# A transformer layer on one core: the order of its stages, planned at build time or written out

## The chip, the cores and the metric

The kernel runs on one core of a Trainium2 chip. The metric is the device time of one execution in microseconds (us), from the first to the last instruction, with the launch around it. Nothing else runs on the core.

## What is computed

One pre-norm transformer layer over x of shape (2, 1024, 128), float32. The attention part: layer norm, Q, K and V by 128x128 weights, 16 heads of 8 elements, a layer norm and a rotary turn of each head of Q and K, causal softmax attention, an output projection and the residual. The second part: layer norm, a softmax router over 16 experts in 4 groups (the best two of the best two groups), experts with 64 inner elements, a shared expert of 128, and the residual. Cut to what matters:

```python
q = layernorm(q, q_gamma, q_beta); k = layernorm(k, k_gamma, k_beta)
q = q * cos + rotate_half(q) * sin
k = k * cos + rotate_half(k) * sin
scores = scale * einsum('bhqd,bhkd->bhqk', q, k)
attn = softmax(where(mask, scores, -inf))
out = einsum('bhqk,bhkd->bhqd', attn, v)
x = x + out @ Wo.T + bo
...
weights, idx = _gate(xf, gate_w, gate_b)
combine = (one_hot(idx, E) * weights[..., None]).sum(1)
h = silu(einsum('td,edi->tei', xf, We1) + be1) * (einsum('td,edi->tei', xf, We3) + be3)
y = einsum('te,ted->td', combine, einsum('tei,eid->ted', h, We2) + be2)
z = silu(xf @ ws1 + bs1) * (xf @ ws3 + bs3) @ ws2 + bs2
x = x + y + z
```

## The kernel before, in words

The 2048 rows are worked in NX = 4 chunks x of 512 rows, two for each batch entry; the 16 heads in NG = 4 groups, so that there are 16 pairs a of chunk and head group (a = 4x + g). All work is cut into 1384 named stages, written here as kind.argument. Each stage runs on one engine, which works through its own stages in the order of one list, SCHEDULE; the semaphores between the engines are counted from that list, so any list that keeps what depends on what computes the same.

- *Preparation of a chunk x.* norm.x (VectorE), norm_apply.x (ScalarE, L978), xT.x (transposition on TensorE, L732), xT_read.x, four tiles qkv.t (TensorE) with qkv_read.t (ScalarE, L933 to L937), headsum.x (VectorE, L1168). The heads' layer norm and rotary turn are on VectorE for chunk 0 (headrstd, rope), and on GpSimd for the others: rstd_pool.x (15 instructions, L1051 to L1058), rope_pool.x (L587 to L593), rope_join.x (L600, L601). qkv_read of chunk x waits until the turn of chunk x-1 is done. Then qT.x, kT.x (transpositions), qT_lead, qT_rest, qT_low (three bfloat16 parts, on ScalarE, VectorE, GpSimd), and stack.x.w.i: six copies each by DMA from SP's queue (for the keys of chunk 0, stack_act, from ScalarE's queue, L625).
- *Maxima of a pair a.* max.a.u (TensorE, L761, L767) with maxred.a.u (VectorE, L1199): 6 units for the even chunks, 14 for the odd ones. Then mmin (VectorE), mneg (GpSimd), mturn (TensorE), mcopy (ScalarE), mrow (DMA), which put the negative maxima into the rows of the queries. The scores of a wait for mrow.a.
- *Attention in bursts s.* scores.s.i (TensorE, L791), exp.s.i (ScalarE, L917) into a ring of six buffers, mask.s.i (GpSimd, L1111) on the diagonal, pv.s (TensorE, L809). There are 80 bursts: three for each pair of an even chunk, seven for each of an odd one. After the last of a pair: leave (ScalarE), oT (TensorE), oT_read (VectorE).
- *After four pairs:* onT, proj, proj_read, norm2, norm2_apply, x2T, x2T_read, gate, gate_read, gate_exp, route1 to route3 (VectorE), cT (TensorE), cT_read (ScalarE, L1018), cstore (DMA) and cload (DMA, L689: the combine weights, spread over the partitions).
- *Experts, nine units n for a chunk:* moeV, moeU (TensorE, L844), moe_v (ScalarE), moe_t (ScalarE, two activations), moe_a (VectorE), moe_g (GpSimd), moe_h (GpSimd, L610; moe_h_dve on VectorE for chunk 3), which needs the loaded weights, moe_y (TensorE, L855; n = 1 adds a bias product, L859). Then y_leave, yturn, final, store.

Each product that another engine reads (a fill, 462 in all) has its PSUM bank or pair of banks; TensorE waits, before it fills a bank again, until the last fill's reader is done. Banks 0 to 5 serve in pairs for scores and maxima, 2 to 6 singly for the rest; bank 7 holds the probability products, bank 6 also the experts' sum.

The list itself comes from plan(), which runs on the host when the program is built. It holds for each stage what must be done before (needs) and an urgency (windows of numbers per chunk and pair), and runs a list schedule over a table of estimated lengths: at each moment each free engine takes the most urgent stage that is ready; a fill takes the first free bank. It returns the order and the banks.

Of the kernel before, what the change touches and what calls it, by code (L numbers as in the profile page):

```python
# [96 lines left out]
LENGTHS = {  # L97
    "pe": {"weights": 1.06, "weights2": .45, "xT": .5, "qkv": .65, "qT": .5, "kT": .5, "scores": .3, "mturn": .25,
           "pv": .96, "oT": .5, "onT": .5, "proj": .9, "x2T": .5, "gate": .95, "cT": .5, "moeU": .86, "moeV": .86,
           "moe_y": .86, "yturn": .5, "max": .25},  # L100
    "act": {"norm_apply": 1.55, "norm2_apply": 1.55, "weights_read": .4, "weights2_read": .2, "xT_read": .49,
            "qkv_read": .9, "qT_lead": .49, "kT_lead": .49, "exp": .93, "leave": .49, "onT_read": .49, "x2T_read": .49,
            "gate_exp": .2, "mcopy": .5, "cT_read": .49, "moe_v": .52, "moe_t": 1.1, "y_leave": .49, "stack_act": 2.0},
    "dve": {"norm": 3.8, "tables": 1.9, "consts": 1.5, "halved": .1, "headsum": 1.2, "headrstd": 3.65, "rope": 6.2,
            "qT_rest": 1.1, "kT_rest": 1.1, "maxred": .6, "oT_read": .55,
            "proj_read": .6, "norm2": 4.0, "gate_read": .45, "route1": 1.8, "route2": 3.25, "route3": 3.45, "mmin": .2,
            "moe_a": .6, "moe_h_dve": .62, "final": .65},
    "pool": {"ones": .3, "xbo": 1.25, "rstd_pool": 5.0, "rope_pool": 6.7, "rope_join": 4.3, "mneg": .5, "tables_pool": 2.8, "qT_low": 1.12, "kT_low": 1.12, "mask": .55,
             "moe_g": 1.15, "moe_h": 1.15},
    "sp": {"stack": 2.0, "mrow": 1.3, "cstore": .6, "cload": 1.3, "store": .6},  # L110
}
ENGINE = {kind: engine for engine, kinds in LENGTHS.items() for kind in kinds}
DMA_DONE = {"stack": 4.4, "stack_act": 4.4, "mrow": 2.6, "cstore": 2.3, "cload": 9.0,
            "store": 3.0}
# [12 lines left out]


def plan():

# [5 lines left out]
    burst_end = {s: max(n for n, (q, _) in enumerate(banks) if q == s) for s in range(len(bursts))}  # L140
# [1241 lines left out]
```

## Time and profile before

| | |
|---|---|
| median of 2 runs | 456.55 us (455.55 to 457.56) |
| the profiled execution's own time | 454.26 us |
| its span, first to last instruction | 452.5 us |
| mean granted TensorE clock | 0.917 of full |

The profile is of one execution. Busy times are sums over an engine's instructions, with matmul ends modelled; instructions of one engine overlap a little, so that the next may start before the last has ended. PE is TensorE, DVE VectorE, ACT ScalarE, POOL GpSimd; PEclk is the granted TensorE clock as a share of full speed. Times in the trace count from the start of the span; a stage is found in it by counting an engine's instructions along its part of the list.

### The profile page before, as it was taken

The numbers are of one execution on the slowest core, as the hardware profiler recorded it, in microseconds if no ns is written. First come the engines' busy times: TensorE is split into PE (matmuls) and PEld (weight loads), VectorE is DVE, ScalarE is ACT, GpSimd is POOL, SyncE is SP. The second block draws the span as 40 slices with busy tenths as digits, with TensorE's granted clock in tenths as the row PEclk, the third lists the DMA queues.
The fourth block names the chain that finished last, engine by engine and source line by source line (L and its number), as shares of the span: only waits on it lengthen the run. The fifth ranks groups of instructions, "written<-read, shape, count | busy, mean of one in ns | idle before, by whom it ended". The sixth has DMA issues, their size and how long they took to land.

```text
span 452.5 us, 6876 instructions
## 1 busy us (share of the span) xinstructions
PE 377.0 (83%) x2295; PEld 137.2 (30%) x2295; DVE 310.2 (69%) x622; ACT 270.0 (60%) x395; POOL 198.8 (44%) x294
## 2 busy tenths in 40 slices
...
GB/s 144 175 127 139 1 37 107 0 1 2 84 57 4 1 52 139 1 1 2 1 143 1 1 96 94 2 1 0 3 0 2 1 3 46 106 85 0 57 132 46
DMA packets 26036, 21.48 MB, mean 47 GB/s; under 512 B 8817, under 2 KB 21778, under 8 KB 25938
## 3 DMA queue, kind: packets, MB, share of 16 engines
...
## 4 chain that ended last, share of the span: by engine, by line
PE 49%; DVE 15%; ACT 10%; DMA 8%; issue 7%; POOL 7%; SPq 2%; ACTq 1%; POOLq 0%; DVEq 0%
PE psum L809 11%; PE psum L791 7%; PE psum L844 6%; PE psum L855 6%; PE psum L767 6%; DMA comb_b<-combine_scratch 5%; DVE mx_full L1199 5%; ACT probs L917 4%; PE psum L732 3%; PE psum L761 3%; DVE mx_diag L1199 3%; PE psum L741 1%; DMA xs<-in_x 1%; ACT sq L934 1%; PE psum L778 1%
## 5 line engine op out<-in xcount | busy, mean ns | idle before, releaser
L917 ACT ACTIVATE probs<-psum 128x1024 f32<-128x1024 f32 x144 | 140.7, 1027 | 23.1 <-PE psum L791 20.8
L1199 DVE TENSOR_REDUCE mx_diag<-psum 128x4 f32<-128x512 f32 (+2 forms) x96 | 97.3, 1042 | 41.0 <-PE psum L767 40.6
L1199 DVE TENSOR_REDUCE mx_full<-psum 128x2 f32<-128x1024 f32 x64 | 76.1, 1220 | 21.6 <-PE psum L767 21.3
L1111 POOL TENSOR_SCALAR_AFFINE_SELECT probs<-probs 128x256 f32<-128x256 f32 (+1 forms) x112 | 47.6, 442 | 90.0 <-ACT probs L917 87.6
L809 PE MATMUL psum<-probs,v_ones 128*9 128x512 f32 (+3 forms) x768 | 79.9, 506 | 6.0 <-POOL probs L1111 5.6
L844 PE MATMUL psum<-x2T,w 128*128 128x512 f32 x144 | 76.4, 635 | 6.0 <-ACT mv L954 2.7
L1121 POOL TENSOR_TENSOR mh<-mh,mv 128x512 f32<-128x512 f32 x36 | 45.6, 1269 | 73.1 <-DVE mv L1271 73.1
L767 PE MATMUL psum<-k_st,q_st 62*128 62x512 bf16 (+3 forms) x384 | 60.8, 351 | 2.9 <-DVE mx_full L1199 2.8
L791 PE MATMUL psum<-q_st,k_st 64*128 64x512 bf16 (+3 forms) x384 | 54.6, 335 | 8.3 <-ACT probs L917 6.0
L855 PE MATMUL psum<-mh,w 128*128 128x512 f32 x72 | 39.9, 652 | 4.9 <-POOL mh L610 3.4
L1271 DVE SCALAR_TENSOR_TENSOR mv<-psum,b,mv 128x512 f32<-128x512 f32 x36 | 26.4, 745 | 24.6 <-ACT mh L966 24.6
L963 ACT ACTIVATE mh<-psum,b1h 128x512 f32<-128x512 f32 x36 | 24.7, 686 | 23.7 <-PE psum L844 23.7
L791 PEld LDWEIGHTS psum<-q_st,k_st 64*128 64x128 bf16 x384 | 15.9, 94 | 71.0 <-ACT probs L917 49.6
L761 PE MATMUL psum<-causal_bf,ident_bf 128*128 128x128 bf16 (+1 forms) x192 | 32.6, 255 | 4.9 <-DVE mx_full L1199 2.0
L954 ACT ACTIVATE mv<-psum,b3h 128x512 f32<-128x512 f32 x36 | 24.5, 682 | 17.9 <-PE psum L844 17.8
L610 POOL TENSOR_TENSOR mh<-mh,comb_b 128x512 f32<-128x512 f32 x24 | 30.3, 1271 | 8.5 <-DMA comb_b<-combine_scratch 7.2
L844 PEld LDWEIGHTS psum<-x2T,w 128*128 128x128 f32 x144 | 23.9, 193 | 32.0 <-issue 14.2
L767 PEld LDWEIGHTS psum<-k_st,q_st 62*128 62x128 bf16 x384 | 16.3, 95 | 41.7 <-issue 19.3
L933 ACT COPY qk<-psum 128x256 f32<-128x256 f32 x16 | 6.1, 378 | 36.5 <-POOL roped L601 20.1
L966 ACT ACTIVATE mh<-mh,ones_col 128x512 f32<-128x512 f32 x36 | 26.0, 722 | 1.2
L809 PEld LDWEIGHTS psum<-probs,v_ones 128*9 128x9 f32 x768 | 13.8, 90 | 34.7 <-issue 31.1
L761 PEld LDWEIGHTS psum<-causal_bf,ident_bf 128*128 128x128 bf16 x192 | 12.7, 99 | 34.9 <-issue 14.6
...
## 6 DMA issues: line engine op xcount, KB each, us to landing
comb_b<-combine_scratch SPq DMA_DIRECT2D x8, 1024.0 KB, 10.0
...
```

The source lines that it names most:

```text
L610: engine.tensor_tensor(h, h, comb_b[:, u, :], ALU.mult).then_inc(weighted, 1)
L761: pe.matmul(v, ident_bf[:, :], causal_bf[:, :].unsqueeze(1).broadcast_to([P, nm, P]), start=True, stop=False, skip_group_check=True)
L767: last = pe.matmul(w[:, par, i * keys:(i + 1) * keys], q_st[r, x % 2, 2 * g + m, q0:q0 + P], k_st[r, b, 2 * g + m, k0:k0 + keys], start=(w ...
L791: last = pe.matmul(w[:, par, col:col + cols], k_st[rows(par), b, 2 * g + m, kt * P:(kt + 1) * P], q_st[rows(par), x % 2, 2 * g + m, q0:q0 ...
L809: last = pe.matmul(acc[32 * j:32 * j + VC, q0:q0 + cols], v_ones[:, b, kt, G * g + j, :], probs[:, n % P_RING, j % 2, col:col + cols], sta ...
L844: pe.matmul(w, (w1 if kind == "moeU" else w3)[:, unit(n), :], x2T[:, x % 2, :], start=True, stop=True).then_inc(work_full, 1)
L855: last = pe.matmul(y, w2[:, unit(n), :], mh[:, at % T_RING, :], start=(n == 0), stop=(n == UNITS - 1), skip_group_check=True)
L917: act.activation(probs[:, n % P_RING, :, :], wpair("scores", (s, i)), ACT.Exp, scale=SCALE).then_inc(exp_done, 1)
L1111: last = pool.affine_select(out=v, in_=v, compare_op=ALU.is_ge, fill=0.0, base=0, pattern=[[0, v.shape[1]], [1, P]], channel_multiplier=-1)
L1121: pool.tensor_tensor(t, t, mv[:, at % V_RING, :], ALU.mult).then_inc(gate_done, 1)
L1199: dve.tensor_reduce(dst[:, a % 2, qt, :, pairs[0]:pairs[0] + nm], w, AX.X, ALU.max, negate=True).then_inc(max_free, 1)
L1271: dve.scalar_tensor_tensor(out=v, in0=wbank("moeU", (x, n)), scalar=b1[:, unit(n):unit(n) + 1], in1=v, op0=ALU.add, op1=ALU.mult).then_inc ...
```

## The change

plan() with its tables is replaced by a string, ORDER, in which each stage stands once, with the bank of its fill behind "@" (two digits for a pair). Its 1384 words are the same stages as before in another sequence, each on the same engine; the functions that emit the stages are the same. The diff, with plan()'s body and most of ORDER left out:

```diff
-LENGTHS = {
-    "pe": {"weights": 1.06, "weights2": .45, "xT": .5, "qkv": .65, "qT": .5, "kT": .5, "scores": .3, "mturn": .25,
...
-    "pool": {"ones": .3, "xbo": 1.25, "rstd_pool": 5.0, "rope_pool": 6.7, "rope_join": 4.3, "mneg": .5, "tables_pool": 2.8, "qT_low": 1.12, "kT_low": 1.12, "mask": .55,
...
-def plan():
...
-    return bursts, banks, units, order, fills
...
-BURSTS, BANK_LIST, UNIT_LIST, SCHEDULE, FILL_BANKS = plan()
+def told(word):
+    stage, _, bank = word.partition("@")
+    kind, *arg = stage.split(".")
+    arg = tuple(int(n) for n in arg)
+    return (kind, arg[0] if len(arg) == 1 else arg), tuple(int(n) for n in bank)
+ORDER = """
+ones.1 ones.0 norm.0 weights.0@6 weights2.0@5 weights_read.0 weights2_read.0 norm.1 xbo.0 xT.0@6 xT_read.0 qkv.0@6
+qkv.1@5 qkv_read.0 qkv.2@4 qkv_read.1 tables.0 qkv.3@3 qkv_read.2 consts.0 qkv_read.3 tables_pool.0 norm_apply.1
+headsum.0 headrstd.0 xT.1@6 xbo.1 xT_read.1 qkv.4@6 qkv.5@5 qkv.6@4 rope.0 qkv.7@3 qkv_read.4 qT.0@2 qT_lead.0 kT.0@6
+qkv_read.5 qT_rest.0 stack.0.0.0 kT_lead.0 qkv_read.6 qT_low.0 kT_rest.0 stack_act.0.1.0 norm.2 stack.0.0.1 kT_low.0
+stack_act.0.1.1 qkv_read.7 halved.0 norm_apply.2 headsum.1 rstd_pool.1 max.0.0@45 max.0.1@23 maxred.0.0 max.0.2@01
+maxred.0.1 max.0.3@45 xT.2@6 maxred.0.2 max.0.4@23 xT_read.2 maxred.0.3 max.0.5@01 qkv.8@6 maxred.0.4 max.1.0@45
+maxred.0.5 max.1.1@23 maxred.1.0 max.1.2@01 maxred.1.1 max.1.3@45 mneg.0 rope_pool.1 maxred.1.2 mturn.0@3 qkv.9@2
+maxred.1.3 max.1.4@01 max.1.5@45 maxred.1.4 maxred.1.5 max.2.0@01 maxred.2.0 max.2.1@45 max.2.2@01 maxred.2.1
+rope_join.1 maxred.2.2 max.2.3@45 maxred.2.3 max.2.4@01 maxred.2.4 qkv.10@5 qkv.11@4 max.2.5@01 mneg.1 qkv_read.8
+maxred.2.5 xbo.2 mcopy.0 qT.1@6 qkv_read.9 mrow.0 kT.1@3 qT_lead.1 mturn.1@2 kT_lead.1 max.3.0@01 qT_rest.1 stack.1.0.0
+mneg.2 qkv_read.10 maxred.3.0 qkv_read.11 qT_low.1 mturn.2@6 kT_rest.1 scores.0.0@01 mcopy.1 max.3.1@45 stack.1.0.1
+exp.0.0 headsum.2 kT_low.1 scores.0.1@23 exp.0.1 scores.1.0@01 maxred.3.1 mask.0.0 exp.1.0 rstd_pool.2 stack.1.1.0
+scores.1.1@23 norm.3 max.3.2@45 exp.1.1 scores.2.0@01 exp.2.0 mrow.1 max.3.3@23 mcopy.2 max.3.4@01 stack.1.1.1
...
+exp.3.0 mask.0.1 qkv.12@6 mask.1.0 pv.0 mask.1.1 mask.2.0 max.4.0@45 exp.3.1 max.4.1@23 maxred.4.0 mask.3.0 pv.1
+rope_pool.2 max.4.2@01 maxred.4.1 pv.2 max.4.3@45 leave.0 maxred.4.2 max.4.4@23 maxred.4.3 max.4.5@01 maxred.4.4
+max.4.6@45 maxred.4.5 max.4.7@23 maxred.4.6 mask.3.1 max.4.8@01 rope_join.2 pv.3 maxred.4.7 max.4.9@45 maxred.4.8
+max.4.10@23 maxred.4.9 max.4.11@01 maxred.4.10 max.4.12@45 mneg.3 maxred.4.11 qkv_read.12 max.4.13@23 xbo.3 maxred.4.12
+scores.4.0@01 oT.0@6 exp.4.0 maxred.4.13 qT.2@5 mask.4.0 scores.4.1@01 qT_lead.2 mmin.4 kT.2@4 oT_read.0 exp.4.1
+scores.5.0@23 qT_rest.2 mturn.3@6 exp.5.0 mask.4.1 scores.6.0@01 qkv.13@5 kT_lead.2 mneg.4 exp.6.0 mask.5.0 kT_rest.2
+scores.6.1@23 pv.4 qT_low.2 exp.6.1 mturn.4@4 mask.6.0 scores.7.0@01 mcopy.3 pv.5 mask.6.1 exp.7.0 kT_low.2 mrow.3
+scores.7.1@23 qkv.14@6 leave.1 exp.7.1 mask.7.0 scores.8.0@01 pv.6 exp.8.0 mask.7.1 max.5.0@23 qkv_read.13 maxred.5.0
+pv.7 mask.8.0 mcopy.4 scores.9.0@01 qkv_read.14 oT.1@5 mrow.4 scores.9.1@23 oT_read.1 exp.9.0 pv.8 qkv.15@6 exp.9.1
+mask.9.0 scores.10.0@01 max.5.1@45 leave.2 mask.9.1 scores.10.1@23 maxred.5.1 exp.10.0 pv.9 exp.10.1 mask.10.0
+scores.11.0@01 oT.2@5 stack.2.0.0 exp.11.0 mask.10.1 max.5.2@23 oT_read.2 qkv_read.15 maxred.5.2 pv.10 mask.11.0
+stack.2.0.1 max.5.3@45 headsum.3 max.5.4@01 scores.12.0@23 pv.11 exp.12.0 maxred.5.3 rstd_pool.3 stack.2.1.0 leave.3
+scores.12.1@23 maxred.5.4 exp.12.1 oT.3@6 max.5.5@45 oT_read.3 stack.2.1.1 max.5.6@23 scores.13.0@01 maxred.5.5 pv.12
...
+maxred.5.11 x2T_read.0 max.5.13@01 rope_join.3 maxred.5.12 gate.0@6 maxred.5.13 max.6.0@45 scores.16.0@23 exp.16.0
+gate_read.0 scores.16.1@01 mmin.5 gate_exp.0 maxred.6.0 exp.16.1 scores.17.0@23 exp.17.0 mneg.5 route1.0 qT.3@6
+mask.16.0 mturn.5@5 mask.16.1 qT_lead.3 scores.17.1@01 mask.17.0 scores.18.0@23 mcopy.5 moeV.0.0@4 exp.17.1 mrow.5
+route2.0 moeU.0.0@5 exp.18.0 mask.17.1 max.6.1@01 moe_v.0.0 mask.18.0 pv.16 moe_t.0.0 pv.17 route3.0 scores.19.0@23
...
+exp.24.1 mask.24.0 max.6.5@23 max.6.6@45 mask.24.1 maxred.6.5 scores.25.0@01 exp.25.0 pv.24 maxred.6.6 mask.25.0
+max.6.7@23 max.6.8@01 maxred.6.7 max.6.9@45 pv.25 maxred.6.8 max.6.10@23 leave.5 maxred.6.9 max.6.11@01 maxred.6.10
+moe_h.0.1 max.6.12@45 maxred.6.11 max.6.13@23 moe_y.0.1 maxred.6.12 maxred.6.13 max.7.0@45 mmin.6 max.7.1@01 maxred.7.0
+max.7.2@23 mneg.6 maxred.7.1 max.7.3@45 maxred.7.2 max.7.4@01 maxred.7.3 max.7.5@23 maxred.7.4 max.7.6@45 maxred.7.5
+max.7.7@01 maxred.7.6 max.7.8@23 maxred.7.7 max.7.9@45 maxred.7.8 max.7.10@01 maxred.7.9 max.7.11@23 maxred.7.10
+max.7.12@45 maxred.7.11 max.7.13@01 maxred.7.12 mturn.6@3 moeV.0.2@2 mcopy.6 maxred.7.13 mrow.6 moeU.0.2@5 moe_v.0.2
+mmin.7 moeV.0.3@4 moe_t.0.2 mneg.7 max.8.0@23 max.8.1@01 moe_v.0.3 moe_a.0.2 maxred.8.0 mturn.7@4 moe_g.0.2 oT.5@5
+mcopy.7 maxred.8.1 max.8.2@23 mrow.7 moe_h.0.2 moeU.0.3@4 maxred.8.2 oT_read.5 max.8.3@01 moe_t.0.3 max.8.4@23
+maxred.8.3 moeV.0.4@5 maxred.8.4 moe_y.0.2 moe_v.0.4 moe_a.0.3 moeU.0.4@3 moe_g.0.3 max.8.5@45 moe_t.0.4 moeV.0.5@2
...
+gate.2@5 exp.76.0 scores.76.1@23 gate_read.2 scores.77.0@01 exp.76.1 pv.75 gate_exp.2 exp.77.0 moeV.2.0@5 route1.2
+scores.77.1@23 mask.77.0 moe_v.2.0 scores.78.0@01 pv.76 exp.77.1 route2.2 oT.14@6 exp.78.0 mask.77.1 scores.78.1@23
+pv.77 exp.78.1 mask.78.0 scores.79.0@01 mask.78.1 moeU.2.0@5 exp.79.0 oT_read.14 yturn.1@4 moe_t.2.0 mask.79.0
+moeV.2.1@3 route3.2 pv.78 moe_v.2.1 pv.79 moeU.2.1@3 leave.15 moeV.2.2@2 final.1 moe_t.2.1 moe_a.2.0 oT.15@6 store.1
+moeU.2.2@4 oT_read.15 moe_v.2.2 moe_g.2.0 moe_a.2.1 cT.2@5 moe_t.2.2 moe_g.2.1 onT.3@6 moeV.2.3@3 cT_read.2 moe_a.2.2
+onT_read.3 moeU.2.3@2 cstore.2 moe_v.2.3 moe_g.2.2 proj.3@6 moe_t.2.3 moeV.2.4@5 proj_read.3 cload.2 norm2.3 moeU.2.4@4
+moe_v.2.4 moeV.2.5@3 moe_t.2.4 moeU.2.5@5 moe_v.2.5 moe_y.2.0 moe_t.2.5 moeV.2.6@3 moe_a.2.3 norm2_apply.3 moe_a.2.4
+moe_g.2.3 moeU.2.6@2 moe_a.2.5 moeV.2.7@4 moe_g.2.4 moe_v.2.6 x2T.3@5 moe_t.2.6 moeU.2.7@3 moe_g.2.5 moe_v.2.7
+moe_a.2.6 x2T_read.3 moeV.2.8@4 moe_g.2.6 moe_t.2.7 gate.3@5 moe_h.2.1 moe_v.2.8 moe_a.2.7 moeU.2.8@2 gate_read.3
+moe_h.2.2 moeV.3.0@4 gate_exp.3 moe_t.2.8 route1.3 moe_y.2.1 moe_h.2.3 moe_v.3.0 moe_h.2.4 moe_y.2.2 route2.3 moe_y.2.3
+moe_h.2.5 moe_y.2.4 moe_h.2.6 moe_y.2.5 moe_a.2.8 moe_g.2.7 moeU.3.0@5 route3.3 moeV.3.1@4 moe_t.3.0 moe_h.2.7
+moe_y.2.6 moe_v.3.1 moe_g.2.8 moeU.3.1@3 moe_y.2.7 moe_t.3.1 moe_h.2.8 moe_a.3.0 cT.3@4 moe_g.3.0 moeV.3.2@5 moe_a.3.1
+cT_read.3 cstore.3 moeU.3.2@4 moe_v.3.2 moe_g.3.1 moe_y.2.8 moe_t.3.2 moeV.3.3@5 cload.3 y_leave.2 moe_a.3.2 moeU.3.3@3
+moe_v.3.3 moe_g.3.2 moeV.3.4@4 moe_t.3.3 moeU.3.4@5 moe_v.3.4 moe_a.3.3 moeV.3.5@2 moe_t.3.4 moe_g.3.3 moeU.3.5@4
...
+moe_g.3.5 moeU.3.7@4 moe_v.3.7 moe_a.3.6 moeV.3.8@3 moe_t.3.7 moe_g.3.6 moeU.3.8@5 moe_h_dve.3.1 moe_v.3.8
+moe_h_dve.3.2 yturn.2@2 moe_t.3.8 moe_y.3.1 moe_a.3.7 moe_h_dve.3.3 moe_g.3.7 moe_h_dve.3.4 moe_h_dve.3.5 moe_y.3.2
+moe_h_dve.3.6 moe_y.3.3 moe_h_dve.3.7 moe_y.3.4 moe_a.3.8 final.2 moe_y.3.5 moe_g.3.8 store.2 moe_y.3.6 moe_h_dve.3.8
+moe_y.3.7 moe_y.3.8 y_leave.3 yturn.3@5 final.3 store.3
+"""
+TOLD = [told(word) for word in ORDER.split()]
+SCHEDULE = [stage for stage, _ in TOLD]
+FILL_BANKS = {stage: banks for stage, banks in TOLD if banks}
...
```

## Rows read from the trace of the kernel before

**Rows 1.** The page's first part: busy us (share), instructions.

```profile
PE 377.0 (83%) x2295; PEld 137.2 (30%) x2295; DVE 310.2 (69%) x622; ACT 270.0 (60%) x395; POOL 198.8 (44%) x294
```

**Rows 2.** Windows of the span: stretch, length, busy us of each engine, PEclk, DMA share, GB/s.

```profile
0.00:142.00 142.00, 98.18 (x601) 38.86 (x605) 100.58 (x216) 64.57 (x117) 83.30 (x134) 0.77 0.32 70
142.00:386.40 244.40, 225.64 (x1558) 75.97 (x1560) 173.25 (x320) 170.31 (x222) 85.37 (x137) 0.99 0.12 27
386.40:452.50 66.10, 53.17 (x154) 22.42 (x142) 36.34 (x87) 35.10 (x58) 30.14 (x24) 0.95 0.35 73
```

**Rows 3.** The chain that ended last, by engine.

```profile
PE 49%; DVE 15%; ACT 10%; DMA 8%; issue 7%; POOL 7%; SPq 2%; ACTq 1%; POOLq 0%; DVEq 0%
```

**Rows 4.** Timeline, first 40 us, ACT and DVE: start, us, engine, line.

```profile
16.85 1.65 ACT L978 ACTIVATE xn<-xs,shift,rstd 128x128 f32<-128x128 f32 x4 [3.35 <-DVE shift L1163]
...
20.85 0.34 ACT L937 COPY v_ones<-psum 128x128 f32<-128x128 f32 x1
...
18.56 0.22 DVE L1289 CAST causal_bf<-causal 128x128 bf16<-128x128 f32 x1
21.23 1.22 DVE L1168 TENSOR_REDUCE ssum<-sq 128x128 f32<-128x1024 f32 x1 [2.45 <-ACT v_ones L937]
...
39.34 1.31 ACTq L625 DMA_DIRECT2D k_st<-parts  x2
```

**Rows 5.** The chain in order of time near 40 us: start, us, what.

```profile
40.02 4.12 DMA k_st<-parts
```

**Rows 6.** Timeline of POOL, 74 to 140 us.

```profile
75.50 0.30 POOL L1051 TENSOR_SCALAR nr_pool<-ssum 128x128 f32<-128x128 f32 x1 [0.23 <-DVE ssum L1168]
...
94.75 2.34 POOL L601 TENSOR_TENSOR roped<-roped,sq 128x1024 f32<-128x1024 f32 x1
...
118.38 0.30 POOL L1051 TENSOR_SCALAR nr_pool<-ssum 128x128 f32<-128x128 f32 x1
...
126.28 1.36 POOL L1111 TENSOR_SCALAR_AFFINE_SELECT probs<-probs 128x256 f32<-128x256 f32 x3
...
136.72 2.37 POOL L601 TENSOR_TENSOR roped<-roped,sq 128x1024 f32<-128x1024 f32 x1
139.03 0.78 POOL L1111 TENSOR_SCALAR_AFFINE_SELECT probs<-probs 128x256 f32<-128x256 f32 x2
```

**Rows 7.** The page's costliest groups: xcount | busy, mean ns | idle before.

```profile
L917 ACT ACTIVATE probs<-psum 128x1024 f32<-128x1024 f32 x144 | 140.7, 1027 | 23.1 <-PE psum L791 20.8
...
L1199 DVE TENSOR_REDUCE mx_full<-psum 128x2 f32<-128x1024 f32 x64 | 76.1, 1220 | 21.6 <-PE psum L767 21.3
...
L844 PE MATMUL psum<-x2T,w 128*128 128x512 f32 x144 | 76.4, 635 | 6.0 <-ACT mv L954 2.7
```

**Rows 8.** The chain in order of time from 385 us on.

```profile
386.50 0.57 ACT combT L1018
...
389.90 12.09 DMA comb_b<-combine_scratch
402.06 1.27 POOL mh L610
...
405.55 1.01 PE psum L827 x8
...
426.30 12.25 DMA comb_b<-combine_scratch
438.58 0.70 DVE mh L610
...
441.50 6.22 PE psum L855 x14
```

**Rows 9.** Windows of two stretches, columns as in rows 2.

```profile
45.00:58.00 13.00, 10.71 (x61) 3.71 (x58) 11.65 (x12) 0.00 (x0) 11.96 (x17) 0.63 0.01 1
...
182.00:186.00 4.00, 4.00 (x12) 0.87 (x10) 2.36 (x2) 0.00 (x0) 2.64 (x3) 0.57 0.00 0
```

More of the change, by code:

```diff
@@ L112 @@
[L112 to L118, printed above, removed]
@@ new lines @@
+exp.36.1 scores.37.0@01 exp.37.0 scores.37.1@23 moeU.0.5@5 exp.37.1 mask.37.0 pv.36 moe_t.0.5 mask.37.1 scores.38.0@01
+scores.38.1@23 pv.37 exp.38.0 moe_a.0.5 moeV.0.6@4 exp.38.1 moe_g.0.5 scores.39.0@01 moe_v.0.6 moeU.0.6@5 mask.38.0
+stack.3.0.0 exp.39.0 mask.38.1 scores.40.0@23 moe_t.0.6 mturn.9@4 mask.39.0 max.11.0@01 stack.3.0.1 moe_h.0.5 pv.38
+maxred.11.0 exp.40.0 moe_a.0.6 pv.39 mneg.10 mcopy.9 max.11.1@01 mask.40.0 leave.7 mrow.9 moe_g.0.6 scores.40.1@23
+maxred.11.1 moe_y.0.5 exp.40.1 moe_h.0.6 max.11.2@45 max.11.3@23 maxred.11.2 scores.41.0@01 mask.40.1 moe_y.0.6
@@ new lines @@
+moe_a.0.8 scores.45.0@01 moe_g.0.7 kT.3@5 scores.46.0@23 exp.45.0 x2T.1@4 moe_g.0.8 kT_lead.3 scores.46.1@01 x2T_read.1
+kT_rest.3 mask.45.0 stack.3.1.0 exp.46.0 gate.1@4 moe_h.0.7 exp.46.1 pv.45 gate_read.1 mask.46.0 moe_h.0.8
+scores.47.0@23 leave.9 scores.47.1@01 moeV.1.0@5 gate_exp.1 exp.47.0 route1.1 mask.46.1 moe_y.0.7 kT_low.3 exp.47.1
+scores.48.0@23 moe_v.1.0 mask.47.0 pv.46 stack.3.1.1 exp.48.0 route2.1 mask.47.1 scores.49.0@01 oT.9@5 exp.49.0
+mask.48.0 moeU.1.0@4 mask.49.0 pv.47 moe_t.1.0 pv.48 route3.1 scores.49.1@01 leave.10 scores.50.0@23 moe_y.0.8 exp.49.1
@@ new lines @@
+maxred.13.12 pv.57 mask.58.0 maxred.13.13 max.14.0@45 max.14.1@23 pv.58 maxred.14.0 max.14.2@01 leave.12 maxred.14.1
+oT.12@5 onT.2@4 maxred.14.2 max.14.3@23 onT_read.2 moeU.1.5@4 oT_read.12 maxred.14.3 max.14.4@01 moe_t.1.5 moeV.1.6@5
+maxred.14.4 max.14.5@23 moe_v.1.6 mmin.13 maxred.14.5 max.14.6@01 mneg.13 moeU.1.6@5 maxred.14.6 max.14.7@23 moe_t.1.6
+moe_a.1.5 max.14.8@01 maxred.14.7 moe_g.1.5 mturn.13@4 mcopy.13 maxred.14.8 mrow.13 max.14.9@23 moe_h.1.5 moe_a.1.6
+max.14.10@01 maxred.14.9 moeV.1.7@4 moe_g.1.6 maxred.14.10 moe_y.1.5 moe_v.1.7 moe_h.1.6 scores.59.0@23 scores.59.1@01
```

303 lines of the change are left out of this document (57 added, 246 removed).

## The prediction

> **What bounds the kernel now.** First the busy times of the engines: TensorE is busy 377.0 of 452.5 us, VectorE 310.2, GpSimd 198.8 [rows 1]. 83% on TensorE could mean that nothing is left, so I next cut the span into three stretches [rows 2]. Until 142.0, where the probability products of burst 16 start (pv.16), TensorE is busy 98 of 142 us at a mean clock of 0.77: here it is not the bound. From there to pv.79, at 386.4, it is busy 225.6 of 244.4 us at 0.99: here it is, with 18.8 us idle. In the last 66.1 us it is busy 53.2. The chain of waits says the same: PE 49%, DVE 15%, ACT 10%, DMA 8%, POOL 7% [rows 3]. So an order can win three things: the head's waits, the 18.8 us, and the end's 12.9; and it can move work from one stretch to another.
>
> **The change part by part.** No instruction comes or goes: both orders hold the same 1384 stages on the same engines (PE 578, ACT 307, DVE 277, POOL 180, SP 42). 265 of the 462 PSUM fills get another bank. On SP, 37 of the 42 keep their relative order; the others are stores, copies for later chunks and the first two combine loads, each due over 12 us after its new place. The planner ran on the host and cost no device time. I walk each stretch with the trace's durations.
>
> *Start.* Now norm_apply.1 stands on ScalarE ahead of three reads of Q, K and V: it starts at 16.85, the reads end at 21.19, and VectorE, done with its constants at 18.78, idles 2.45 us before headsum.0 at 21.23 [rows 4]. The new order reads all four tiles first, so headsum.0 follows the constants: -2.4 (0 to -2.45, the idle itself). Behind it, ScalarE issues the last keys' copies at 39.34 [rows 4], after qkv_read.6 and .7, and waits for DMA that lands at 44.14 [rows 5]. In the new order one read lies between the leading parts and both stack_act's issues follow, so that landing comes at about 41.1, 3 us earlier. What is late next is GpSimd.
>
> *Chunks 1 and 2.* rstd_pool.1 starts 1.7 earlier, but qT.1 and mcopy.0 then stand behind qkv_read.8 (bank 6, ScalarE's queue), so the first exponential gains only about 2 us. Two more maxima units are done by then. On GpSimd, rstd_pool.2, rope_pool.2 and rope_join.2 now run from 75.50 to 97.09, with masks between [rows 6]. In the new order headsum.2 stands ahead, so they run from about 68 to 90; masks 0.1 to 3.0 wait for 7.8 us, the products of bursts 0 to 2 with them. VectorE covers that with norm.3 and the rest of head group 3. The 14 maxima of group 4, at most 1.22 us each [rows 7], then go from 79 to 94.5.
>
> *Chunk 3.* This is the largest hole of the head. rstd_pool.3 (118.38 to 126.28) stands ahead of the masks of bursts 10 and 11, and the ring of six probability buffers stops behind them; rope_pool.3 and rope_join.3 end at 139.09, and mask.16.0 starts at 139.03 [rows 6]. In the new order rstd_pool.3 stands behind mask.11.0; the next mask is that of burst 16, and bursts 12 to 15 need none. Before it, ScalarE has 14 exponentials of 1.03 [rows 7], three reads of 0.9 (the three that end at 21.19 [rows 4]) and six short copies, 20 us; I add 2 for waits (my estimate), from 93 to 115. With headsum.3, rstd_pool.3 runs 116.4 to 124.2. GpSimd then has no masks to do: rope_pool.3, rope_join.3 and mneg.5, 11.5 us together as now between the masks and 139.09 [rows 6], end at 135.7, and mask.16.0 starts at 136.0. Behind rope_join.3, qT.3, mturn.5, two scores, an expert pair and a maximum take TensorE until 139.7, where pv.16 starts: **-2.3** against 142.0. Bounds: ScalarE without those waits and a shorter queue, -6; VectorE, which has 18 us of maxima and norm2.0 to do from 116.3 and is due at 135, late by 4, +2.
>
> *Middle.* TensorE has less to do between pv.16 and pv.79 in the new order: five expert products, one moe_y, one gate, one x2T and one cT lie outside it, one score more inside. A product of 512 columns is two instructions of 635 ns that overlap [rows 7]; seven in a row take 6.22 us, 0.89 each, a gate 1.01 [rows 8]. At 1.0 a large product and 0.6 a small one: 5 + 1 + 1 + 0.6 + 0.5 - 0.4 = 7.7 us. The middle now takes 244.4 us for 225.6 of work, 1.083 per us; at this rate -7.7 is **-8.3**. Bounds: the 18.8 us of idle halved as well, -17.7; the saving lost to a VectorE-paced run (below), 0. 111 exponentials stay inside either way, so ScalarE's share is unchanged.
>
> *End.* cT_read.2 ends at 387.07, with pv.79; the combine weights land at 401.99 and moe_h.2.1 starts at 402.06 [rows 8]. In the new order cT.2 stands behind moeU.2.1, moeV.2.2, oT.15 and moeU.2.2, and cT_read.2 behind moe_t.2.2: three products, a transposition, then two activations and the copy, 5.7 us later relative to pv.79. On SP, store.1 is then past and nothing is queued ahead of cload.2. Cover: between pv.79 and moe_y.2.1 TensorE has 16 expert products, three others of about 1.0 and four transpositions, some 21.5 us, and the weights are there after 21. So the slip itself is hidden; what costs is the work that was moved here, three expert products, one moe_y and one cT, 4.5 us, against 12.9 us idle now [rows 2]. The second load (426.30, lands at 438.55) waits for route3.3 as before; by my walk it lands 51.7 after pv.79 against 51.5, and 17 us of expert work then ends 53.5 after it, against 52.3 now. With the eight last products as now: **+2.1**. Bounds: the whole slip, +5.7; none, 0.
>
> Sum: -2.3 - 8.3 + 2.1 = -8.5. The profiled execution took 454.26 (span 452.5); that gives 445.8. It lies 2.3 under the median of the runs, 456.55, so 448 would be the figure on the median's footing; I say **446.5**.
>
> **Rivals.** *The idle of the middle goes too* (half of 18.8): 437. For it: the planner's table takes rstd_pool for 5.0 us where the trace has 7.9 [rows 6]; the new order gives rstd_pool.1 the time of eight maxima before rope_pool.1 is due, the old one three. Against: TensorE is at 92% already.
>
> *No net change*: mneg.5 waits for VectorE (+4), the end slips (+3.6 more): 454. For it: both margins are under a microsecond in my walk.
>
> *Slower: the clock falls in a run of maxima.* After pv.25 the new order has 18 maxima units with one other product, about 20 us of VectorE and 11 of TensorE, where now expert products lie between them. In the present trace such a stretch, 45 to 58 us, ran at a granted clock of 0.63, and 182 to 186, after VectorE and the weights had held TensorE up, at 0.57 with TensorE busy throughout [rows 9]; the two levels are 1.2 and 2.4 GHz. The run itself is VectorE's and loses nothing. Price: the 18 us of TensorE work from mturn.6 to pv.26 at half the clock, +18, total 463.8 or 464. It decides from 8.5 us of such work on. Against it: the fall at 182 lasted 4 us and went up under load.
>
> The Trainium skill's page "TensorE: Matmul & The Clock Gate" (Part 1: The HAM clock gate) says the slow clock is the default and that sustained activity releases it. By that rule the rival's loss ends soon after dense work resumes, which by the row from 182 to 186 would cost 2 to 4 us: the sum would then be 449 instead of 464. That row agrees with it, so the rival has a small chance.
>
> **How the numbers follow.** Forecast 0.46 (440 to 452; 0.30 of it below 447.4, which is 2% under the median of 456.55, about what a measurement can tell from no change), idle gone 0.20, no net change 0.22, clock 0.12 (0.10 past 2%). Faster 0.30 + 0.20 = 0.50; slower 0.10; within 2% 0.40. Range: from beyond the first rival, 433, to 460, which leaves out most of the slow case and the far end of the fast one.
>
> **What would show it.** headsum.0 at 18.8; first maximum near 41.5; rope_join.3 done near 135, no mask waiting behind rstd_pool.3; pv.16 near 140; pv.16 to pv.79 near 236 us with TensorE at 92%; the first load of the end landing some 20 us after pv.79 without TensorE idling for it. Wrong if TensorE's clock is under 0.9 over the 20 us after mturn.6, or if TensorE idles over 3 us before moe_y.2.1, or if the middle's share falls under 90%.

## The result and the profile after

The order written out takes 466.34 us (median of 11 runs, 462.98 to 467.75), the kernel before, on the same chips, 456.82 (10 runs, 453.39 to 459.81). The ratio is 1.0201, 95% interval 1.0164 to 1.0239: slower by some 2%, outside the range of the forecast (446.5, from 433 to 460). The ratios, here and below, compare runs within 1.5% of the fastest of the same kernel, so that they need not be the quotients of the medians given.

The page's first part, of the kernel after, against [rows 1]:

```profile
PE 384.5 (83%) x2295; PEld 142.1 (31%) x2295; DVE 323.3 (70%) x622; ACT 268.5 (58%) x395; POOL 198.8 (43%) x294
```

Its chain that ended last, by engine, against [rows 3]:

```profile
PE 43%; DVE 25%; ACT 9%; DMA 8%; issue 8%; POOL 4%; SPq 2%; ACTq 0%; POOLq 0%; DVEq 0%
```

The same instructions, but VectorE is busy 13 us longer and holds 25% of the chain instead of 15%. Windows of the kernel after, cut as in [rows 2] at pv.16 and pv.79 (columns as there):

```profile
0.00:148.50 148.50, 102.28 (x611) 42.13 (x611) 115.70 (x246) 67.62 (x126) 84.49 (x135) 0.77 0.30 67
148.50:393.70 245.20, 224.08 (x1532) 74.63 (x1534) 163.38 (x281) 162.89 (x208) 81.44 (x133) 0.94 0.12 26
393.70:463.80 70.10, 58.10 (x166) 25.34 (x154) 44.22 (x97) 37.94 (x62) 32.90 (x26) 0.91 0.34 73
```

The forecast had pv.16 at 139.7, a middle of 236.1 and an end of 68.2. It missed by 8.8, 9.1 and 1.9 us, together 19.8, against 19.7 between 445.8 and the profiled 465.51. TensorE's clock in the middle fell from 0.99 to 0.94.

*Front.* Up to the last normalization of chunk 3 the walk held. Timeline of POOL, kernel after, against [rows 6]:

```profile
114.19 0.30 POOL L908 TENSOR_SCALAR nr_pool<-ssum 128x128 f32<-128x128 f32 x1 [1.64 <-DVE ssum L1025]
...
122.08 2.38 POOL L444 TENSOR_TENSOR qk<-qk,hrstd 128x1024 f32<-128x1024 f32 x1
124.54 1.98 POOL L447 TENSOR_TENSOR sq<-qk,g_cos 128x1024 f32<-128x1024 f32 x1
126.48 2.08 POOL L450 TENSOR_TENSOR roped<-qk,g_sin 128x512 f32<-128x512 f32 x2
128.63 1.96 POOL L457 TENSOR_TENSOR sq<-sq,g_add 128x1024 f32<-128x1024 f32 x1
130.68 2.34 POOL L458 TENSOR_TENSOR roped<-roped,sq 128x1024 f32<-128x1024 f32 x1
140.59 0.20 POOL L927 CAST negmax<-mx_diag 128x16 bf16<-128x16 f32 x1 [7.57 <-DVE mx_diag L1187]
```

rstd_pool.3 starts at 114.19 and rope_join.3 ends at 133.02, 2 us before the forecast's 135. Then GpSimd idles 7.57 us before mneg.5 (the last row): it waits for the maxima on VectorE. Timeline of VectorE beside it:

```profile
121.51 0.87 DVE L1003 BATCH_NORM_STATS2 stats<-xs 128x6 f32<-128x128 f32 x4
...
122.83 1.65 DVE L1012 TENSOR_SCALAR rstd<-mean_var 128x4 f32<-128x4 f32 x1
124.52 0.17 DVE L993 TENSOR_SCALAR seed<-rstd 128x4 int32<-128x4 int32 x1
124.72 1.81 DVE L995 SCALAR_TENSOR_TENSOR nr<-seed 128x4 f32<-128x4 f32 x1
126.57 0.99 DVE L996 TENSOR_TENSOR nr<-nr,rstd 128x4 f32<-128x4 f32 x1
...
130.85 2.19 DVE L995 SCALAR_TENSOR_TENSOR nr<-seed 128x4 f32<-128x4 f32 x1
133.08 0.16 DVE L996 TENSOR_TENSOR nr<-nr,rstd 128x4 f32<-128x4 f32 x1
...
133.55 2.68 DVE L1056 TENSOR_REDUCE mx_diag<-psum 128x4 f32<-128x512 f32 x3
```

This is norm2.0. Its instructions on 4 numbers a partition take 0.16 or 0.17 us when nothing runs on GpSimd (shown below), and here up to 2.19. Each long one ends within 0.03 us of a GpSimd instruction: 124.48 and 124.46, 126.53 and 126.52, 133.04 and 133.02. So norm2.0 takes 12.1 us (121.5 to 133.6), the six maxima behind it end at 139.6, and TensorE, whose banks they hold, does nothing from 126.2 to 134.4. When it starts again it runs at half clock (0.50 below), and from the end of mneg.5 (141.1) to pv.16 it takes 7.4 us:

```profile
130.40:147.50 17.10, 12.16 (x53) 6.39 (x54) 15.35 (x38) 8.32 (x14) 5.94 (x11) 0.50 0.01 2
```

*Middle.* From pv.25 (169.0) to pv.26 (211.5) the new order takes 42.5 us, the old one 33.0. Windows of the kernel after; the second lies within the first:

```profile
169.00:211.50 42.50, 35.80 (x166) 11.98 (x164) 32.25 (x38) 11.67 (x17) 10.01 (x13) 0.76 0.08 15
174.80:195.30 20.50, 16.88 (x56) 4.75 (x55) 15.36 (x17) 1.26 (x2) 0.83 (x4) 0.50 0.00 0
```

At first TensorE stands for combine weights that land at 173.1 and is in moe_y.0.1 until 178.3, while VectorE idles 4 us; then VectorE runs the 14 maxima of group 7 with nothing else on TensorE, at half clock; then TensorE does the experts. Three products at the two ends of the slow stretch are long: moe_y.0.1, moeV.0.2 and moeU.0.2 take 3.8, 2.1 and 1.6 us.

*End.* The first load of combine weights lands 20 us after pv.79, as forecast, but now beside the last route on VectorE: route1.3 to route3.3 take 18.5 us (413.6 to 432.2), 14.9 before. From the chain, against the second load of [rows 8]:

```profile
436.17 12.10 DMA comb_b<-combine_scratch
```

### The profile page after: what moved, and what is told of

Read it like the earlier page. It is cut to its first block, busy times and chain, and to the rows that moved or that the text cites. A ratio compares the mean times of both kernels' runs of the same rounds, so it can differ in the third digit from the quotient of the medians.

```text
span 463.8 us, 6876 instructions
## 1 busy us (share of the span) xinstructions
PE 384.5 (83%) x2295; PEld 142.1 (31%) x2295; DVE 323.3 (70%) x622; ACT 268.5 (58%) x395; POOL 198.8 (43%) x294
## 3 DMA queue, kind: packets, MB, share of 16 engines
q1 hardware_dynamic: 24610, 19.99, 19.7%
## 4 chain that ended last, share of the span: by engine, by line
PE 43%; DVE 25%; ACT 9%; DMA 8%; issue 8%; POOL 4%; SPq 2%; ACTq 0%; POOLq 0%; DVEq 0%
PE psum L666 11%; PE psum L701 6%; DVE mx_full L1056 6%; PE psum L648 6%; ACT probs L774 5%; PE psum L624 5%; DMA comb_b<-combine_scratch 5%; DVE mx_diag L1056 5%; PE psum L712 4%; PE psum L589 3%; PE psum L618 3%; DVE nr L995 2%; PE psum L598 1%; POOL mh L467 1%; POOL mh L978 1%
## 5 line engine op out<-in xcount | busy, mean ns | idle before, releaser
L1056 DVE TENSOR_REDUCE mx_full<-psum 128x2 f32<-128x1024 f32 x64 | 75.3, 1218 | 21.2 <-PE psum L624 21.0
L666 PE MATMUL psum<-probs,v_ones 128*9 128x512 f32 (+3 forms) x768 | 77.8, 498 | 2.1 <-ACT probs L774 0.8
L701 PE MATMUL psum<-x2T,w 128*128 128x512 f32 x144 | 77.7, 655 | 1.1 <-ACT mv L811 0.7
L624 PE MATMUL psum<-k_st,q_st 62*128 62x512 bf16 (+3 forms) x384 | 65.2, 373 | 8.2 <-DVE mx_full L1056 6.5
L618 PE MATMUL psum<-causal_bf,ident_bf 128*128 128x128 bf16 (+1 forms) x192 | 34.2, 267 | 25.8 <-DVE mx_diag L1056 13.4
L712 PE MATMUL psum<-mh,w 128*128 128x512 f32 x72 | 41.1, 674 | 6.4 <-POOL mh L467 5.7
L648 PEld LDWEIGHTS psum<-q_st,k_st 64*128 64x128 bf16 x384 | 16.6, 95 | 61.6 <-ACT probs L774 44.9
L701 PEld LDWEIGHTS psum<-x2T,w 128*128 128x128 f32 x144 | 26.0, 204 | 29.0 <-issue 18.6
L883 ACT COPY maxT<-psum 8x512 bf16<-8x512 bf16 x16 | 9.1, 566 | 39.0 <-PE psum L635 39.0
L927 POOL CAST negmax<-mx_diag 128x16 bf16<-128x16 f32 x16 | 3.1, 196 | 60.9 <-DVE mx_diag L1187 50.0
```

Of the source, the lines that this page charges most:

```text
L618: pe.matmul(v, ident_bf[:, :], causal_bf[:, :].unsqueeze(1).broadcast_to([P, nm, P]), start=True, stop=False, skip_group_check=True)
L624: last = pe.matmul(w[:, par, i * keys:(i + 1) * keys], q_st[r, x % 2, 2 * g + m, q0:q0 + P], k_st[r, b, 2 * g + m, k0:k0 + keys], start=(w ...
L648: last = pe.matmul(w[:, par, col:col + cols], k_st[rows(par), b, 2 * g + m, kt * P:(kt + 1) * P], q_st[rows(par), x % 2, 2 * g + m, q0:q0 ...
L666: last = pe.matmul(acc[32 * j:32 * j + VC, q0:q0 + cols], v_ones[:, b, kt, G * g + j, :], probs[:, n % P_RING, j % 2, col:col + cols], sta ...
L701: pe.matmul(w, (w1 if kind == "moeU" else w3)[:, unit(n), :], x2T[:, x % 2, :], start=True, stop=True).then_inc(work_full, 1)
L712: last = pe.matmul(y, w2[:, unit(n), :], mh[:, at % T_RING, :], start=(n == 0), stop=(n == UNITS - 1), skip_group_check=True)
```

## The experiments

The first 114 us of one and the same order differ by up to 3.7 us between executions (rstd_pool.3 starts between 113.9 and 117.5), so stages are compared from rstd_pool.3 or from pv.25 on. The times stand beside the kernel before as it ran in the same batch of runs: 456.45 for the first four, 455.97 for the next four, 455.08 for the last.

**The late norm2.0.** The stages named stand behind maxred.6.0 in the order string:

```
-scores.14.1@01 proj_read.0 max.5.8@45 exp.14.1 norm2.0 scores.15.0@23 ...
-... maxred.5.8 norm2_apply.0 ... x2T.0@6 ... x2T_read.0 ... gate.0@6 ... gate_read.0 ... mmin.5
+... mmin.5 maxred.6.0 norm2.0 ... mask.17.0 norm2_apply.0 x2T.0@6 scores.18.0@23 x2T_read.0 gate.0@6 gate_read.0
```

> The second norm of chunk 0 (norm2.0), its products and its gate move behind the 14 maxima of head group 5; nothing else changes. Theory (the port): norm2.0 took 12.1 us, instead of 3.7, only because rope_pool.3 and rope_join.3 ran on GpSimd beside it; maxima that read PSUM are not lengthened. Then the 14 maxima end near 131 instead of 139.6, mneg.5 starts near 134 behind rope_join.3 instead of 140.6, pv.16 starts at 140 to 142 instead of 148.5, and the time is some 7 us lower: 459. Rival (VectorE simply has too much to do before burst 16, and an order only moves the wait): pv.16 within 2 us of 148.5 and the time within 2 of 466.

463.46 us, ratio 1.0126 (1.0062 to 1.0191). The maxima end at 132.7 instead of 139.6 (this execution's front is 2.7 later, so 9.6 us gained), and mneg.5 starts at 135.6, right behind rope_join.3, as expected. But pv.16 starts at 149.7: I had left it behind x2T.0, gate.0 and qT.3 on TensorE, and exp.17.1 behind norm2_apply.0 on ScalarE, and these now wait for the late norm2.0. The wait moved, and from 135 on TensorE ran at a granted clock of 0.50.

**GpSimd waits for norm2.0.** One line, and no other change:

```
 elif kind == "rope_pool":
+    if arg == 3:
+        pool.wait_ge(norm2_ready, 1)
```

> The changed kernel with one wait more: GpSimd starts rope_pool.3 only when norm2.0 has ended. Theory (the port): norm2.0 falls from 12.1 to about 3.7 us and ends near 125.3; rope_join.3, 10.9 us of GpSimd behind it, ends 3.4 later at 136.4; the maxima end at 132 or 133; mneg.5 starts at 136.5 instead of 140.6, pv.16 at 144.5, and a kernel with one wait more is some 4 us faster: 462. Rival (norm2.0's small instructions were slow for a reason of their own, their semaphores or VectorE's queue): norm2.0 stays near 12 us, rope_join.3 ends near 144.5, and the time rises to 469 or more.

459.63 us, ratio 1.0076 (1.0043 to 1.0110). Timeline of VectorE of this kernel, its norm2.0 (the line numbers are two higher here):

```profile
125.52 0.17 DVE L1014 TENSOR_SCALAR rstd<-mean_var 128x4 f32<-128x4 f32 x1
125.72 0.17 DVE L995 TENSOR_SCALAR seed<-rstd 128x4 int32<-128x4 int32 x1
125.93 0.16 DVE L997 SCALAR_TENSOR_TENSOR nr<-seed 128x4 f32<-128x4 f32 x1
126.12 0.16 DVE L998 TENSOR_TENSOR nr<-nr,rstd 128x4 f32<-128x4 f32 x1
```

And its GpSimd:

```profile
127.99 2.36 POOL L444 TENSOR_TENSOR qk<-qk,hrstd 128x1024 f32<-128x1024 f32 x1 [3.28 <-issue]
...
138.85 0.20 POOL L927 CAST negmax<-mx_diag 128x16 bf16<-128x16 f32 x1
```

norm2.0 takes 3.7 us, rope_pool.3 starts 3.28 us late, and mneg.5 follows rope_join.3 without a gap. From rstd_pool.3 to pv.25 it takes 48.1 us instead of 54.8, and the time is 6.7 lower, more than the 4 expected: 4.4 are gained ahead of mneg.5, and 2.3 between it and pv.16. With a wait added the ratio falls from 1.0201 to 1.0076, and the intervals do not meet: the collision is shown. The maxima behind norm2.0 now run beside rope_pool.3 and are not longer (1.81 us for two); they read PSUM.

**The experts between the maxima.** Same stages from pv.25 to the scores of burst 26, in another order:

```
-max.6.11@01 maxred.6.10 moe_h.0.1 max.6.12@45 maxred.6.11 max.6.13@23 moe_y.0.1 ... max.7.13@01 ... moeV.0.2@2 ... moeU.0.2@5
+max.6.11@01 moeV.0.2@4 maxred.6.10 moe_v.0.2 moeU.0.2@5 max.6.12@23 ... moeV.0.3@4 max.7.0@23 ... max.7.4@23 ... moe_y.0.1
```

> The stretch from pv.25 to the scores of burst 26 holds the same stages, but the expert products moeV.0.2 to moeV.0.5 stand between the maxima (on banks 4 and 5, the maxima on the pairs 2,3 and 0,1), and moe_y.0.1 stands behind max.7.4, when its combine weights have landed. Theory A (28 maxima on VectorE and then expert products on TensorE, one after the other): pv.25 to pv.26 falls from 42.5 to about 35.5 us, the time to 459. Theory B (only the half clock of 174.8 to 195.3 costs): if the clock stays at 0.5 the stretch keeps over 40 us, and if it rises the stretch loses the 3.5 us by which moe_y.0.1, moeV.0.2 and moeU.0.2 were long, 39 us, time 463. Theory C (the loss is given back later): stretch shorter, time within 2 of 466.

> The edits of the late norm2.0 and of the interleaved stretch together. If the two losses are separate: 466 - 7 - 7 = 452, under the kernel before (456.8). If they share a cause (the half clock): the two together give no more than the larger alone, 459.

Alone 463.34 us (1.0137, 1.0085 to 1.0190); with the late norm2.0 456.95 (0.9994, 0.9963 to 1.0026). pv.25 to pv.26 takes 39.1 and 38.5 us, not 35.5. Window of that stretch in the kernel with the one edit:

```profile
171.10:210.20 39.10, 34.07 (x168) 11.35 (x167) 33.11 (x38) 12.22 (x17) 9.93 (x13) 0.83 0.08 15
```

The clock holds 1.00 until 194, but the experts are used up by then, and the last maxima before burst 26 again run alone, with the clock at 0.50 from 198 to 210. Theory B, that only the half clock costs, gave 39 us and 463, which is what the one edit measured; moe_y.0.1, moeV.0.2 and moeU.0.2 take 2.2, 1.1 and 1.0 us in it, 3.2 less together than in the kernel after. So the clock can account for the 3.4 us, and this edit, which changes order and clock at once, does not tell them apart. The two edits together give 9.4 us where 2.9 and 3.0 stood alone; the rest is in the last section.

**The wait of moe_y.0.1, and the clock.** moe_y.0.1 moved behind max.7.13; and, in another kernel, products done twice:

```
-max.6.13@23 moe_y.0.1 maxred.6.12 ...
+max.6.13@23 maxred.6.12 ... max.7.13@01 maxred.7.12 moe_y.0.1 mturn.6@3
```

```
+twice = what == "full" and (6, 10) <= (a, u) <= (9, 1)
-for i, m in enumerate(pairs):
+for i, m in list(enumerate(pairs)) * (1 + twice):
```

> The changed kernel with one stage moved: moe_y.0.1, which held TensorE from 174.5 to 178.3 and VectorE idle from 175.2 to 179.0 until its combine weights had landed, stands behind max.7.13. If the wait for the combine weights is what the middle lost there: pv.26 some 4 us earlier relative to pv.25 (38.5 instead of 42.5), time 462. If only the low clock is: moe_y.0.1 is as long as before at its new place, 41.5, and the time 465.

> The changed kernel with TensorE doing the products of the full maxima units from 6.10 to 7.13 twice (each starts its sums anew, so the sums stay): 22 more pairs of products of 512 columns where TensorE was idle. If the half clock from 174.8 to 195.3 is what the stretch loses: the clock stays at 1.0, moe_y.0.1, moeV.0.2 and moeU.0.2 take 2.2, 1.1 and 1.1 instead of 3.8, 2.1 and 1.6 us, pv.25 to pv.26 takes 39 instead of 42.5, and a kernel with more work is some 3.5 us faster, 463. If VectorE's 18 maxima in a row are the loss and the clock is only a sign of it: 42.5 and 466 whatever the clock. If the doubled units pace the run: over 45 us, 469.

466.48 us (1.0246, 1.0186 to 1.0305) and 467.17 (1.0262, 1.0206 to 1.0317). (The second text has the count wrong: only units 0 to 7 of group 7 are full, so 8 pairs, 16 products, were added.) Window of pv.25 to pv.26 without the wait:

```profile
169.60:212.20 42.60, 35.82 (x170) 12.29 (x171) 32.18 (x38) 11.72 (x17) 10.00 (x13) 0.76 0.07 13
```

And with the products doubled, that stretch and the one that ran at 0.50 (all is 2.2 us later in this execution):

```profile
171.20:213.80 42.60, 37.62 (x186) 12.54 (x188) 32.34 (x38) 11.73 (x17) 10.01 (x13) 0.80 0.07 14
177.00:197.50 20.50, 18.40 (x72) 5.24 (x71) 15.37 (x17) 1.26 (x2) 0.84 (x4) 0.59 0.00 1
```

pv.25 to pv.26 takes 42.5, 42.6 and 42.5 us. Taking VectorE's 4 us of waiting away gives nothing, since the product then stands behind the run, where VectorE waits for it (7.2 us before moe_a.0.2, 3.2 in the kernel after). It takes 4.1 us there, as long as before, which the text gave as the sign that only the low clock is the loss. The doubled products did not make the test they were meant for: the clock came up only in part (0.59 instead of 0.50), under VectorE's run, and moe_y.0.1, moeV.0.2 and moeU.0.2 still took 3.7, 2.1 and 1.5 us. So these runs clear the wait. They leave open whether the stretch loses by the slow clock of those products, which the 3.2 us suggest, or by VectorE's run and TensorE's products standing one behind the other.

**Front and middle set anew.** In the first, pv.16 to pv.18 stand ahead of x2T.0; the second has, besides, the scores of bursts 26 to 37 alternating with the maxima of groups 7 to 10:

```
+... scores.18.0@23 exp.18.0 mrow.5 mask.17.1 pv.16 max.6.1@45 mask.18.0 norm2_apply.0 pv.17 maxred.6.1 x2T.0@6 x2T_read.0 pv.18
```

```
+... scores.27.0@01 maxred.7.7 exp.27.0 max.7.8@23 moe_g.0.4 scores.27.1@45 maxred.7.8 exp.27.1 pv.26 max.7.9@01 scores.28.0@23 ...
```

> As e1_norm2_late, but the products of bursts 16 to 18 stand ahead of the second norm's products, its gate and the first experts on TensorE, and exp.17.1 and exp.18.0 ahead of norm2_apply.0 on ScalarE. Theory: e1 freed VectorE and GpSimd (mask.16.0 at 136.1) but its pv.16 stood behind work that hangs on norm2.0; with that out of the way pv.16 starts near 138 instead of 149.7, and since x2T.0 to moeU.0.0 (some 8 us) now come behind it, pv.25 starts near 163 instead of 170.3: time 456 to 458. Rival (the second norm's chain, gate, route and combine weights, is the real bound, whatever stands ahead of it): pv.25 past 167, time 462 or more.

> The front of e5 and another middle: from pv.25 on, the scores of bursts 26 to 37 start as soon as head group 6's maxima are done and alternate one for one with the maxima of groups 7 to 10, instead of waiting until 28 maxima are through; the experts stand between. Theory (VectorE's run of maxima and TensorE's run of products, one after the other, is what the middle loses): pv.25 to pv.36 takes about 54 us instead of 63.8, the granted clock stays at 1.0 there, and the time is 456 - 9 = 447 to 449, under the kernel before. Rival (VectorE's later runs take it back): pv.36 earlier by as much, but pv.36 to pv.52 longer than 78.3 by some 8 us, time 456.

460.87 us (1.0149, 1.0100 to 1.0198) and 453.34 (0.9954, 0.9914 to 0.9994). In the first, pv.16 starts at 134.8 and pv.25 at 164.3, 50.4 us after rstd_pool.3 (54.8 in the kernel after): 4 us, against 8 to 10 expected, and a time between those of the theory and the rival. norm2.0 still takes 4.3 us beside the end of rope_join.3 and mneg.5, and gate, route and experts now fill the time behind pv.16. In the second, pv.25 to pv.36 takes 56.5 us. Windows of it there:

```profile
164.70:221.20 56.50, 48.40 (x328) 15.35 (x328) 37.99 (x44) 31.19 (x37) 13.72 (x23) 1.00 0.05 10
```

and in the kernel after:

```profile
169.00:232.80 63.80, 56.83 (x344) 17.56 (x346) 42.42 (x48) 31.30 (x38) 13.75 (x23) 0.84 0.05 10
```

7.3 us less, at a clock of 1.00; here too order and clock changed together. Four of them are given back at once (pv.36 to pv.43: 27.5 instead of 23.5, the maxima put off), and four more come from pv.43 to pv.52, which is told last. The time, half a per cent under the kernel before, lies between those of the theory (447 to 449) and the rival (456).

**The route alone.** GpSimd holds moe_h.2.1 until the last route is done:

```
+if (x, n) == (2, 1):
+    engine.wait_ge(comb_ready, 4)
```

> The changed kernel with one wait more, at the end: GpSimd starts moe_h.2.1 only when route3.3 has ended on VectorE. Theory (the port): the route of the last chunk, 18.6 us from 413.6 to 432.2 with moe_h.2.1 to moe_h.2.8 beside it, takes 9 to 10.5 us alone, so the last combine weights land near 440 instead of 448.3. What the time does then: moe_y.2.1 to moe_y.2.8 start 9 us later and are paced by GpSimd (1.25 each), so most of it is given back, 463 to 466. Rival (the route is slow for its own reasons): 18 us, the second load where it was or later, 470 or more since moe_y waits in vain.

469.24 us, 1.0302 (1.0246 to 1.0359). Two instructions of route1.3 in this kernel's VectorE timeline:

```profile
413.74 0.22 DVE L1103 TENSOR_TENSOR lg<-lg,red 128x64 f32<-128x64 f32 x1
414.00 0.22 DVE L1104 TENSOR_TENSOR lg<-lg,gate_bb 128x64 f32<-128x64 f32 x1
```

and the same two in the kernel after, with a reduction of the same route:

```profile
414.09 1.13 DVE L1101 TENSOR_TENSOR lg<-lg,red 128x64 f32<-128x64 f32 x1
415.26 1.19 DVE L1102 TENSOR_TENSOR lg<-lg,gate_bb 128x64 f32<-128x64 f32 x1
...
420.11 0.25 DVE L1109 TENSOR_REDUCE gsm<-pair_sums 128x16 f32<-128x96 f32 x1
```

The route takes 8.9 us instead of 18.5: the second place where the collision makes a chain longer. But cT.3 stands on TensorE behind moe_y.2.7, which now waits for GpSimd, and starts at 436.8 instead of 432.3. The edit cures the route and loses 3 us by the queue behind it, which the expectation left out.

**Three more orders.** On top of the kernel with front and middle set anew: another end (route of chunk 2 and its load earlier), another front (masks of bursts 16 to 18 ahead of rope_join.3), and both:

```
+... exp.74.0 moe_h.1.8 gate_read.2 ... route1.2 ... route2.2 ... route3.2 ... cT.2@4 exp.78.0 cT_read.2 cstore.2 cload.2
```

```
+... mask.17.1 scores.18.0@01 exp.18.0 mask.18.0 rope_join.3 pv.16 ... norm2.0 mneg.5 mturn.5@3
```

> e7_both2 with another end: the gate and the route of chunk 2 follow x2T.2 at once, cT.2, its read, store and load stand ahead of pv.77 instead of behind pv.79, and moe_h.2.1 to moe_h.2.3 run between the gate products of experts 3 to 6, ahead of the last route. Theory: the first load lands near pv.79 instead of 20 us behind it, the last route has some three products fewer beside it on GpSimd and takes about 15 us instead of 18.3, and the time is 3 us under e7_both2's 453.3: 450. Rival (the end is bound by TensorE's work, 58 of 70 us, or by the last load alone): 453.

> e7_both2 with another front: the scores of bursts 16 to 18 stand between the last maxima of group 5 and their masks ahead of rope_join.3, so that TensorE has work from 126 to 134, where e7_both2 left it idle and the clock fell to 0.5. Theory: pv.16 near 131 instead of 135, pv.25 near 161 instead of 164.7, time 449 to 450. Rival (norm2.0, its gate and route, or qT.3, are later now and take it back): pv.25 at 164 or later, 453.

> Both edits, e11_end's and e12_front2's: if they are separate, 446 to 447, over 2% under the kernel before; if the end is bound by its loads alone, 450.

The end: 452.66 us, 0.9950 (0.9909 to 0.9990), against 453.34 and 0.9954 no gain that stands out of the noise, so its rival is nearer: the last route takes 16.6 us instead of 18.3. The front is a miss, 461.33 (1.0121, 1.0071 to 1.0171), and both 459.49 (1.0090, 1.0056 to 1.0124). pv.16 comes at 133.6, but rope_join.3, pushed back by the masks, ends at 139.8, with norm2.0 beside it (5.9 us) and mturn.5 behind mneg.5 at TensorE's head. Windows of that front:

```profile
134.00:140.00 6.00, 1.98 (x26) 0.44 (x18) 5.36 (x12) 0.76 (x1) 5.51 (x6) 0.96 0.00 0
140.00:150.00 10.00, 6.43 (x34) 3.42 (x38) 3.61 (x21) 6.10 (x11) 0.22 (x1) 0.50 0.01 2
```

TensorE is busy 1.98 of 6 us and then runs at half clock: the hole I meant to fill opened one burst later.

## Why the prediction was wrong

*Start: right.* headsum.0 moved from 21.2 to 17.7 (forecast 18.8), the first maximum from 44.3 to 41.1 (41.5). *Chunks 1 and 2: right;* rope_join.2 ends at 90.6, where the walk had 90.

*Chunk 3: the step that failed.* "Rope_pool.3, rope_join.3 and mneg.5, 11.5 us together" runs through only if the maxima are done. The text named that bound, VectorE "late by 4", and took it at +2; GpSimd waited 7.6 us for it, and pv.16 came 8.8 late. The term mis-sized is norm2.0: taken at no more than its length in the old order (4.8 us), it measured 12.1, because the new one puts it beside rope_pool.3. That made mneg.5 end 5.4 us late. The other 3.4 came behind it: the forecast had 4.0 us from there to pv.16, and it took 7.4, with TensorE at a mean clock of 0.57; how much of that is the clock's was not tried. The trace of before had the signs: its norm2.0 took 4.8 us where the three others took 3.7, and its last route 14.9, which alone takes 8.9. The Trainium skill's page "Advanced Engine Details and Errata" (section "GPSIMD Details") says that GpSimd shares a read and a write interface with VectorE and conflicts with VectorE instructions that have two SBUF inputs or run in a 2-port mode. The traces agree for VectorE and add the size: an instruction that reads two tensors from SBUF waits for the end of the GpSimd instruction beside it (up to 2.19 us instead of 0.16). GpSimd's own instructions were no longer for it (rope_pool.3's first 2.38 us, and 2.36 alone).

*Middle: the saving came only where the clock held.* The sum took 7.7 us of TensorE work off, at the old order's rate, and put the slow clock at nothing. In the kernel with the two edits (late norm2.0, interleaved experts), whose middle holds the same products, the middle takes 236.9 us, with TensorE busy 217.0 of them at a mean clock of 0.98: the forecast's 236.1 and 92%. In the kernel after it takes 245.2 at 0.94: 4.0 us more from pv.25 to pv.26 and 4.2 more from pv.43 to pv.52, each with TensorE at half clock in a part of it; the last 1 us was not looked for. Of the 4.2, in one and the same order, 2.9 are products at half clock and 1.3 a later load (last section); in the 4.0 clock and order are not told apart. The slow rival saw the run of 18 maxima and said that it "is VectorE's and loses nothing"; the three products at its ends lost 3.2 us. That rival's total, 463.8, is near the 465.5 measured by accident: its price, 18 us of products at half clock behind the run, did not come, since the clock was back at 195.3, 3.6 us after mturn.6. The page that the forecast cited from the Trainium skill ("TensorE: Matmul & The Clock Gate", Part 1: The HAM clock gate) says that activity releases the slow clock; the trace agrees. None of the forecast's three signs of being wrong turned up: the clock over the 20 us after mturn.6 was 0.91, TensorE idled 1.1 us before moe_y.2.1, and its share of the middle was 91%, since a product at half clock is busy for longer (moe_y.0.1 3.8 us instead of 2.2).

*End: right in the mechanism, one term short.* The slip of cT_read.2 is covered; TensorE is busy 19.5 of the 20.2 us before the weights land. The second load lands 54.6 us after pv.79 instead of 51.7: the last route again met moe_h on GpSimd. The forecast's 51.5 for the old order counts from the end of cT_read.2; from pv.79 it was 52.2. And its 53.5 against 52.3 us gives +1.2; where the other 0.9 of the +2.1 come from it does not say.
